# The experts' second bias: from a three-row product on TensorE to an addition on VectorE

**Profiler page.** The page is one execution under the profiler, slowest core; times in us unless marked ns, Lnnn a source line. Parts: engine busy times, 40 slices in busy tenths (PEclk is TensorE's granted clock), DMA queues, the critical chain, the costliest instruction groups (busy, mean ns, idle before and its releaser), DMA issues.

```text
span 1227.9 us, 20041 instructions
## 1 busy us (share of the span) xinstructions
PE 1014.9 (83%) x5488; PEld 807.6 (66%) x5489; DVE 743.8 (61%) x1654; ACT 591.6 (48%) x1528; POOL 627.3 (51%) x610
## 2 busy tenths in 40 slices
PE   2789859995777777777867684599999999999996
PEld 1356535553656665666655463499999999999995
DVE  9999956664586777777777898433333333333330
ACT  0455335558776667766766732233333333333331
POOL 4382247777777777766767720133333333333332
PEclk9799879997788888888888776699999999999998
DMA  7012023333333333333333569622222222222221
GB/s 168 26 41 89 29 68 107 103 104 105 102 104 101 106 101 104 97 93 92 98 95 98 167 229 329 196 36 35 35 35 35 35 35 35 35 35 35 35 36 18
DMA packets 54991, 105.07 MB, mean 86 GB/s; under 512 B 15353, under 2 KB 37118, under 8 KB 52870
## 3 DMA queue, kind: packets, MB, share of 16 engines
q0 software_dynamic: 31312, 70.38, 23.0%
q1 hardware_dynamic: 22995, 32.95, 8.7%
q10 hardware_dynamic: 611, 0.92, 0.3%
HBM read 85.51 MB, written 18.69 MB: 85 GB/s over the span
## 4 chain that ended last, share of the span: by engine, by line
PE 53%; DVE 26%; issue 11%; DMA 3%; DVEq 3%; POOL 1%; ACT 1%; SPq 0%; POOLq 0%; ACTq 0%
PE ps L764 16%; PE ps L775 16%; PE ps L634 7%; DVE arena_c L1232 7%; PE ps L681 5%; PE ps L643 4%; DVE arena_a L1163 4%; DVE arena_a L1157 2%; DVE arena_c L1282 2%; DMA arena_c<-y_d,arena_e 1%; DVEq L1220 1%; PE ps L754 1%; POOL arena_c L517 1%; PE ps L773 1%; DVEq L1218 1%
## 5 line engine op out<-in xcount | busy, mean ns | idle before, releaser
L517 POOL DMA_INDIRECT arena_c<-y_d,arena_e x415 | 406.8, 980 | 150.2 <-issue 88.1
L634 PE MATMUL ps<-arena_c,arena_e 128*125 128x256 f32 x830 | 257.5, 434 | 114.2 <-DVE arena_c L1232 98.7
L634 PEld LDWEIGHTS ps<-arena_c,arena_e 128*125 128x125 f32 x830 | 160.5, 212 | 190.9 <-issue 157.0
L543 POOL DMA_INDIRECT out<-arena_a,bn x56 | 92.3, 1648 | 278.9 <-ACT arena_a L1001 275.9
L1232 DVE TENSOR_TENSOR arena_c<-arena_c,ps 125x256 f32 x415 | 172.6, 416 | 101.9 <-PE ps L634 84.4
L866 ACT ACTIVATE arena_e<-arena_e 128x125 f32<-128x125 bf16 x415 | 190.7, 509 | 71.4 <-PE ps L634 56.5
L990 ACT ACTIVATE arena_d<-ps,small 128x128 f32<-128x128 f32 x448 | 121.9, 383 | 185.5 <-PE ps L764 185.5
L775 PE MATMUL ps<-arena_c,arena_d 128*128 x896 | 208.4, 386 | 0.0
L775 PEld LDWEIGHTS ps<-arena_c,arena_d 128*128 128x128 f32 x896 | 165.6, 190 | 27.0
L1511 DVE TENSOR_SCALAR arena_a<-ps,small 128x128 f32<-128x128 f32 x112 | 40.8, 406 | 169.4 <-PE ps L754 169.4
L764 PEld LDWEIGHTS ps<-arena_a,arena_d 128*128 128x128 f32 x896 | 106.4, 195 | 2.6 <-DVE arena_a L1511 1.2
(11 more groups left out here) (324 smaller groups left out, 1352.0 us busy)
## 6 DMA issues: line engine op xcount, KB each, us to landing
arena_c<-in_W SPq DMA_DIRECT2D x8, 1024.0 KB, 8.9
arena_a<-in_W SPq DMA_DIRECT2D x8, 1024.0 KB, 11.8
arena_c<-y_d,arena_e POOLq DMA_INDIRECT x415, 2.8
x<-in_x SPq DMA_DIRECT2D x5, 560.0 KB
z_d<-x SPq DMA_DIRECT2D x5, 560.0 KB
out<-x SPq DMA_DIRECT2D x5, 560.0 KB
y_d<-arena_c SPq DMA_DIRECT2D x15, 125.0 KB
y_d<-arena_a SPq DMA_DIRECT2D x10, 125.0 KB
```

The lines of the kernel that those rows point to most:

```text
L517: pool.indirect_dma_start(ring[:, b % GR, :], None, io["y_d"], bass.IndirectOffsetOnAxis(gix[:, b:b + 1], 0)).then_inc(gth[b % GR], 16)
L543: pool.indirect_dma_start(io["out"], bass.IndirectOffsetOnAxis(home[:, b:b + 1], 0), ysb[b % 2], None, compute_op=ALU.add, oob_is_err=True ...
L634: nc.tensor.matmul(pair(b), sel[b % SR], ring[:, b % GR, :], start=True, stop=True).then_inc(g_mm, 1)
```

**Old kernel.**

| | before |
|---|---|
| time, median of 3 runs | 1228.65 us (1227.75 to 1229.95) |
| profiled execution: its own time, its span | 1229.71 us, 1227.9 us |
| PE busy | 1014.9 us, 83% |
| PEld busy | 807.6 us, 66% |
| DVE busy | 743.8 us, 61% |
| POOL busy | 627.3 us, 51% |
| ACT busy | 591.6 us, 48% |
| chain that ended last, by engine | PE 53%, DVE 26% |
| chain, by line | L764 (first layer) 16%, L775 (second layer) 16%, L773 (bias product) 1% |

**Task.**

```python
probs = jax.nn.softmax(xt @ Wr + br, axis=-1)
top_p, top_idx = jax.lax.top_k(probs, 2)
weights = top_p / top_p.sum(axis=-1, keepdims=True)
...
xe = xn[None, :, :] * ln_g[:, None, :] + ln_b[:, None, :]
h = jax.nn.gelu(jnp.einsum('end,edh->enh', xe, W1) + b1[:, None, :], approximate=False)
y = jnp.einsum('enh,ehd->end', h, W2) + b2[:, None, :]
y_tok = jnp.transpose(y, (1, 0, 2))
sel = jnp.take_along_axis(y_tok, top_idx[:, :, None], axis=1)
out = (weights[:, :, None] * sel).sum(axis=1)
```

**Modification.** The product of three rows and the splitting of the bias go. `b2` is instead loaded whole into every partition (`b2s`, 1 MB in SBUF), and VectorE adds `b2s[expert]` times the gate column to `ysb` after ScalarE's copy. GpSimd's scatter waits for that addition (`m_bias`) and no longer for the copy (`m_y`). In VectorE's order the addition for block b-1 stands behind the normalising of block b+2. The buffers `xeT` and `ysb` move to another arena, since `b2s` takes their room.

```diff
-        b2s = A[0:3, NE * 2 * H:NE * 2 * H + NE * C // 2].bitcast(BF16).rearrange("p (e c) -> p e c", e=NE)
+        b2s = A[:, NE * 2 * H:NE * 2 * H + NE * C].rearrange("p (e c) -> p e c", e=NE)
...
-        cut = cutter(A[:, NE * (2 * H + C // 2):])
+        cut = cutter(node)
         xeT = [cut(2 * 128).rearrange("p (k n) -> p k n", k=2) for _ in range(2)]
         ysb = [cut(C) for _ in range(2)]
...
-            sp.dma_start(b2f, io["b2"]).then_inc(b_in, 16)
...
-            sp.wait_ge(b_split, 1)
-            for i, part in enumerate((bhi, bmid, blo)):
-                sp.dma_start(b2s[i:i + 1, :, :], part).then_inc(b3_in, 16)
...
             sp.dma_start(z_t[112:T, :, C:ZW], gates[112:T, :, :]).then_inc(g_out, 16)
+            sp.dma_start(b2s, io["b2"].partition_broadcast(128)).then_inc(b_in, 16)
             for e in (5, 6):
                 load_w2(e)
...
-                pool.wait_ge(m_y, b + 1)
+                pool.wait_ge(m_bias, b + 1)
...
-            pe.wait_ge(b3_in, 48)
...
-                nc.tensor.matmul(out, ones3[0:3, :], b2s[:, ds(e, 1), :], start=True, stop=False)
                 for k in range(8):
-                    mm = nc.tensor.matmul(out, gel[s][:, 128 * k:128 * k + 128], W2[:, ds(e, 1), k, :], start=False, stop=(k == 7))
+                    mm = nc.tensor.matmul(out, gel[s][:, 128 * k:128 * k + 128], W2[:, ds(e, 1), k, :], start=(k == 0), stop=(k == 7))
...
-            v.wait_ge(b_in, 16)
-            chain(V.tensor_copy(bhi, b2f))
-            chain(V.tensor_tensor(b2f, b2f, bhi, ALU.subtract))
-            chain(V.tensor_copy(bmid, b2f))
-            chain(V.tensor_tensor(b2f, b2f, bmid, ALU.subtract))
-            V.tensor_copy(blo, b2f).then_inc(b_split, 1)
...
-            v.wait_ge(b3_in, 48)
...
+            def add_bias(b, s):
+                e = v.value_load(expert_row[0:1, ds(b, 1)], min_val=0, max_val=NE - 1)
+                need(v, m_y, b + 1)
+                V.scalar_tensor_tensor(ysb[s % 2], b2s[:, ds(e, 1), :].rearrange("p e c -> p (e c)"), wcol[:, s:s + 1], ysb[s % 2],
+                                       ALU.mult, ALU.add).then_inc(m_bias, 1)
+
...
                 if not isinstance(b, int) or b + 2 < TB:
                     normalise((s + 2) % 4, r + (s + 2) // 4)
+                if isinstance(b, int) and b == 1:
+                    v.wait_ge(b_in, 16)
+                if not isinstance(b, int) or b >= 1:
+                    add_bias(b - 1, (s + 3) % 4)
             over(v, TB, 4, expert_v, ahead=2)
+            add_bias(TB - 1, (TB - 1) % 4)
```

More of the change, by code:

```diff
@@ L259, in build @@
         ksum = cut(NG)[0:T, :]
-        b2f = ED[0:NE, 3660:3660 + C]
         cut = cutter(D)
-        bhi, bmid, blo = [cut(C // 2, BF16)[0:NE, :] for _ in range(3)]
         zT = [cut(2 * T).rearrange("p (k n) -> p k n", k=2) for _ in range(2)]
@@ L293, in build @@
         msum_b = cut(100, BF16)[0:T, :]
-        assert NE * 2 * H + NE * C // 2 + 2 * 256 + 2 * C <= OC * N
+        assert NE * 2 * H + NE * C <= OC * N
         cut = cutter(bn)
@@ L353, in build @@
         l_hot, l_own, l_tile, l_mm, l_idx = sem("list_hot"), sem("list_owner"), sem("list_tile"), sem("list_mm"), sem("list_indices")
-        w1_in, w2_in, b_in, b_split, b3_in = sem("w1_in"), sem("w2_in"), sem("b_in"), sem("b_split"), sem("b3_in")
+        w1_in, w2_in, b_in = sem("w1_in"), sem("w2_in"), sem("b_in")
         xs_in = [sem(f"xs_in{k}") for k in range(4)]
@@ L358, in build @@
         gate_w = sem("gate_weights_ready")
+        m_bias = sem("m_bias_added")
         m_wc, m_xn = sem("m_wc"), sem("m_rows_normalised")
```

**Estimate beforehand.** TensorE was taken to pace the expert loop, near 7.44 us per block after the change. The sum was 1228.65 - 11.8 (bias product) + 0.5 + 0.5 (outside the loop) = about 1218 us, between 1214 and 1222.5.

**Outcome.** Run time went down by 1.8%.

The change took the kernel from 1228.42 us to 1206.47 us (medians of 8 runs each; 1202.92 to 1207.93 after). The ratio is 0.9819, with a 95% interval from 0.9806 to 0.9832: 22 us, about twice the gain that was forecast.

What follows compares the result with a forecast made beforehand.

Steps and rivals of the forecast that it cites:

- the place: Expert loop: the TensorE queue sets the pace, a block falling from about 7.65 us to near 7.44 us.
- the first term: Three-row bias product of L773 on TensorE: its 0.21 us leaves all 56 blocks, 11.8 us gained.
- The loop of addition, scatter, gather and normalising: VectorE and GpSimd, from bias addition to next bias addition: 6.6 us in all, under 7.44, so it should not bind.
- The strongest way to a slower kernel: Gather's landing stretches, bias loop of 7.9 us sets the period: about 1243 us; slower by over 0.2% given 0.08.
- The tail: After the loop: the last block pays the VectorE addition once, about +0.5 us.
- the start of the loop: Before the loop: 1 MB broadcast load costs 0 to 2 us, removed tiny vector operations gain up to 1 us.

**Why the prediction was right about the place and wrong about the size.**

The forecast was 1218 us, between 1214 and 1222.5; it came out at 1206.5.

**The main cause.** A product of three rows between products of 128 rows costs TensorE more than itself. The bias product stood at the head of each block's second layer, behind the transposition, and held up each block by 0.406 us: 0.11 us are the product, and 0.30 us are the price of its low row count between full-height neighbours. That the row count is the cause is shown. The same product over 128 rows instead of three, in the same type and place, had no idle time ahead and made a turn of the loop (one block) 7.35 us long in place of 7.65; with the product left out the turn took 7.24 us. In bf16 with 64 rows the kernel took 1230.0 us, with 65 rows 1213.7 us, and the idle time of 0.17 us ahead of the product was there in the one and not in the other. The same three rows in f32, the type of the neighbours, kept it.

TensorEngine Tiling (Array Packing) of the Trainium skill lists modes of 128, 64 and 32 rows (Available Configurations) and says: "Changing tiling mode (not just tile) drains the TensorE" (Key Properties). The step between 64 and 65 rows agrees with that, and by this reading the 0.30 us is the price of the way to another mode and back. That it is a drain no run here shows by itself.

**The step that failed** is the first term: the product's row in the chain of waits, 0.21 us, was taken as all that it costs, 56 x 0.21 = 11.8 us. It cost 0.406 us in each block, 22.7 us over the 56; the 54 turns that lie on the chain between block 2 and the end gave 21.9 us. The missing half stood in the profile before, and two views of it were not read as the product's. By the starts of the weight loads, 0.17 us of idle time, put down to "issue", stand ahead of the product's load. By the modelled ends on which the chain of waits goes, it is in the second layer's own row, 3.65 us for passes that take 3.46 us when no low product precedes them. These are two views of the same time, not two costs to be added. Either would have been seen by asking what this place would look like with a product of the neighbours' height. The forecast let the second layer's first load stand where the product's had stood; it starts 0.19 us earlier still, under the running transposition.

**The place was right.** The loop is paced by TensorE, before and after; its turn fell by what left its queue and by nothing else. With the product left out and nothing added, the turn was 7.245 us, as with the addition on VectorE, and the kernel took 1205.35 us, ratio 0.9825 (0.9809 to 0.9842), against 0.9819 (0.9806 to 0.9832): the moved work is free within these intervals.

**The loop of addition, scatter, gather and normalising** was put at 6.6 us, under a turn of 7.44. The addition took 0.48 us where 0.4 to 0.5 was estimated, and the register read with its hand-over 0.36 to 0.45 us, where nothing else was waited for, in place of some 0.7. From the addition to the end of the normalising passed 5.92 to 7.81 us, and in 50 of the 56 blocks the addition then still had to wait for ScalarE's copy. So the loop did not set the pace, even with the turn at 7.25 us, but the margin is thinner than the forecast had it. The strongest way to a slower kernel, a gather whose landing stretches, did show up in places: near the end of the loop the landing took 2.8 to 3.0 us in place of 1.9, and 7.70, 7.33 and 7.52 us passed between additions, more than a turn. TensorE's turns stayed at 7.24 to 7.25 us through it. What stretched the landing stays open; that it stayed with a few blocks was luck as far as the forecast goes, which had no row for it.

**The edges.** The tail grew by 0.98 us where 0.5 was forecast: the addition and its hand-overs took 0.65 us, the scatter's landing 3.86 in place of 3.71, and the remaining 0.18 us come after the start of the last scatter. For the start of the loop a net loss of 0.5 us was forecast (0 to 2 us lost to the 1 MB load, up to 1 us gained by the removed splitting); in the two profiles it came 1.28 us earlier. This term stays open: two kernels with the same steps ahead of the loop, those with the bias product over 65 and over 128 rows, differ by 6 us in where their loops begin, so a single profile can't show an effect of 1 us there.

**What to carry to other kernels.**

Price a small product on TensorE by its place between its neighbours, not by its row: compare the time from the weight load before it to the weight load after it with the same distance between products of equal height. A product of 3 or of 64 rows between full-height ones cost 0.41 us here, one of 65 or of 128 rows 0.11 us, so padding the operand with zero rows is the first thing to try; that alone brought this kernel to 1210.1 us, four fifths of what moving the bias to VectorE brought. An idle time of a fixed size ahead of the same instruction in every turn, as the 0.17 us here, is to be suspected as part of that instruction's price, even if the profile calls it issue.

**What the runs showed of the hardware that was not expected.**

The row count of the bias product acts as a step: with 3 and with 64 rows it has 0.17 us of idle time ahead of its weight load, with 65 and 128 none. A second three-row product behind the first costs 0.11 us, so it is the change that is paid for and not the product.

GpSimd's scatter became longer, from 1648 to 1805 ns in the mean, in the kernel after. There it runs at the same time as VectorE's weight copy in 53 of 56 blocks and takes 1.59 to 2.21 us; in the three others it takes 1.55 to 1.57. Before, the two fell together in 8 of 56 blocks, with scatters of 1.59 to 2.48 us, against 1.55 to 1.65 us in the other 48. So longer scatters go with the copy in both kernels, though not each time, and no run separated the two. GpSimd has idle time, and the turn did not change.

VectorE's slack shrank, too. In the kernel after, its small columns came so late in 13 of the 53 turns between 795 and 1185 us that the profile shows them as what released ScalarE's first GELU; before, it shows TensorE in every turn between 820 and 1200 us. One of the 13:

```profile
988.65 1.38 DVE L1489 COPY arena_e<-arena_a 128x2048 f32 x1 [1.03 <-issue]
989.94 0.16 DVE L1490 COPY small<-small 128x2 f32 x1
...
990.15 2.18 ACT L984 ACTIVATE arena_d<-ps,small 128x128 f32<-128x128 f32 x8 [3.18 <-DVE small L1490]
```

TensorE did not notice (the next first layer still came 7.25 us after the last), but in such turns no room is left on VectorE ahead of the GELU.
